# Transposing h and the last rows of x1 on TensorE instead of by DMA, and loading part of y earlier

### What is the reference?

```python
# layer 0: attention with adj added twice to the logits
q, k, v = x @ Wq.T + bq, x @ Wk.T + bk, x @ Wv.T + bv
a = q @ k.T / sqrt(512) + adj + adj
x1 = layernorm(x + softmax(a) @ v)
# layer 1: two graph convolutions through 128 features
h = relu(adj @ (x1 @ W1) + b1)          # y = x1 @ W1, 4096x128
out = layernorm(x1 + adj @ (h @ W2) + b2)
```

### What was edited?

h stays fp32 after its relu; TensorE transposes it into PSUM with an identity (four 128x128 transposes a chunk, after half step 4 of the next chunk), and ScalarE and VectorE split it from PSUM straight to its place, at half step 5. The last x1 rows are transposed in the same way at half step 8 of the first chunk (the earlier 31 blocks still go by DMA). Three pieces of y (256 KB each) are loaded in the last three steps of attention instead of with the first units.

```diff
+H_AT, H_OUT_AT = 4, 5
+X1_LAST = 8
+Y_EARLY = 3
...
+            def load_y(kb):
+                sp.wait_ge(p_qk, TAIL + 2)
+                for i in range(2):
+                    sp.wait_ge(d_y[i], 16 * len(range(i, Y_DRAM, 2)))
+                sp.dma_start(y_hl[:, TW * kb:TW * (kb + 1), :, :].rearrange("p t two f -> p t (two f)"),
+                             y_dram[TW * kb:TW * (kb + 1)].rearrange("t p n -> p t n")).then_inc(d_unit[kb], 16)
+
             def load_first_unit(kb):
-                if kb < Y_DRAM // TW:
...
+                if Y_EARLY <= kb < Y_DRAM // TW:
+                    load_y(kb)
...
+                if 0 <= s - (NS - Y_EARLY) < Y_EARLY:
+                    load_y(s - (NS - Y_EARLY))
...
             store_x1(NT - 1)
-            transpose_x1(NT - 1)
...
-            def transpose_h(c):
-                sp.wait_ge(a_h, c + 1)
-                sp.wait_ge(v_h, c + 1)
-                sp.dma_start_transpose(h_blocks[:, c, :, :], h_split[c % 2]).then_inc(d_h[c % 2], 16)
-
-            h_done = 0
             for l in range(KB + 2, len(loads)):
-                while h_done < NC and loads[l][3] > NB * (h_done + 1) + 4:
-                    transpose_h(h_done)
-                    h_done += 1
                 load_unit(l)
...
             def y_rows(r):
-                pe.wait_ge(d_x1t, 16 * (r + 1))
+                if r < NT - 1:
+                    pe.wait_ge(d_x1t, 16 * (r + 1))
+                else:
+                    pe.wait_ge(a_x1, NT)
+                    pe.wait_ge(v_xl, NT)
...
+            def last_x1_transposes():
+                pe.wait_ge(v_x1, NT)
+                for k in range(KD):
+                    last = pe.transpose(x1t_bank[:, P * k:P * (k + 1)], xr[:, P * k:P * (k + 1)], ident)
+                last.then_inc(p_x1, 1)
+
+            def h_transposes(c):
+                pe.wait_ge(a_hs, TW * (c + 1))
+                if c < 2:
+                    pe.wait_ge(v_r, NT - 1 + c)
+                else:
+                    pe.wait_ge(a_h, c - 1)
+                    pe.wait_ge(v_h, c - 1)
+                for j in range(TW):
+                    last = pe.transpose(ht_bank[c % 2][:, P * j:P * (j + 1)], hs[c % 2][:, P * j:P * (j + 1)], ident)
+                last.then_inc(p_h, 1)
...
+                if n == 0 and b == X1_LAST:
+                    last_x1_transposes()
                 if n == 0 and b == Y_LAST[0]:
                     y_rows(NT - 1)
...
                     if conv == 1 and k == 0:
-                        pe.wait_ge(d_h[i % 2], 16 * (i // 2 + 1))
+                        pe.wait_ge(a_h, i + 1)
+                        pe.wait_ge(v_h, i + 1)
...
                 last.then_inc(p_unit, 1)
+                if 1 <= n <= NC and b == H_AT:
+                    h_transposes(n - 1)
...
+            def last_x1_hi():
+                act.wait_ge(p_x1, 1)
+                act.wait_ge(p_y, NT - 1)
+                act.activation(x1T[:, 0:KD, :], x1t_bank[:, :].rearrange("p (k n) -> p k n", n=P), ACT.Copy, scale=X1_UP).then_inc(a_x1, 1)
...
-                act.activation(h_split[c % 2][:, 0:CW], hs[c % 2], ACT.Copy).then_inc(a_h, 1)
+
+            def h_hi(c):
+                act.wait_ge(p_h, c + 1)
+                act.activation(h_part[:, c, 0, :], ht_bank[c % 2][:, :], ACT.Copy).then_inc(a_h, 1)
...
-                dve.tensor_tensor(h_split[c % 2][:, CW:2 * CW], hs[c % 2], h_split[c % 2][:, 0:CW], ALU.subtract).then_inc(v_h, 1)
+                dve.tensor_tensor(h_part[:, c, 1, :], ht_bank[c % 2][:, :], h_part[:, c, 0, :], ALU.subtract).then_inc(v_h, 1)
```

More of the change, by code:

```diff
@@ L215, in gnn_program @@
         h_flat = flat(xv[:, 6 * TW:8 * TW, :]).bitcast(F16)
-        h_blocks = h_flat.rearrange("p (c b f) -> p c b f", c=NC, f=F)
         h_hl = h_flat.rearrange("p (c two t f) -> p c two t f", c=NC, two=2, f=F)
+        h_part = h_flat.rearrange("p (c two n) -> p c two n", c=NC, two=2)
         slots = [xT[:, 2 + i, :, :, :].rearrange("p b c n -> p (b c n)") for i in range(6)]
@@ L225, in gnn_program @@
         hs = [ring[:, i, :] for i in range(2)]
-        h_split = [ring[:, 2 + i, :].bitcast(F16) for i in range(2)]
         z_f = [ring[:, 4 + i, :] for i in range(Z_RING)]
@@ L245, in gnn_program @@
         at_bank = bank[2:4]
+        ht_bank = bank[4:6]
+        x1t_bank = bank[7]
         d_small, d_bv, d_w1, d_b1, d_wv, d_wvt, d_late = (
@@ L261, in gnn_program @@
         d_unit = [sem(f"d_unit{i}") for i in range(SLOTS)]
-        d_h = [sem(f"d_h{i}") for i in range(2)]
         d_res = [sem(f"d_res{i}") for i in range(O_RING)]
         d_out = [sem(f"d_out{i}") for i in range(O_RING)]
-        p_pre, p_v, p_g, p_qk, p_pv, p_y, p_adj, p_unit, p_o = (sem("p_" + s) for s in "pre v g qk pv y adj unit o".split())
+        p_pre, p_v, p_g, p_qk, p_pv, p_y, p_adj, p_x1, p_unit, p_h, p_o = (
+            sem("p_" + s) for s in "pre v g qk pv y adj x1 unit h o".split())
         a_bias, a_xs, a_wv, a_m, a_w1, a_xt, a_v, a_gf, a_g, a_sum_s, a_exp, a_p, a_ah, a_x1, a_y, a_hs, a_h, a_z, a_o = (
@@ L374, in _ @@
             units_dram = at_dram.rearrange("(c r k) p n -> c k p r n", r=TW, k=KB)
-            def load_first_unit(kb):
-                if kb < Y_DRAM // TW:
[L378 to L382, removed]
+            def load_y(kb):
[4 more added lines that the diff above has]
+                             y_dram[TW * kb:TW * (kb + 1)].rearrange("t p n -> p t n")).then_inc(d_unit[kb], 16)
+            def load_first_unit(kb):
+                if Y_EARLY <= kb < Y_DRAM // TW:
+                    load_y(kb)
                 if kb < 6:
@@ L471, in _ @@
             store_x1(NT - 1)
-            transpose_x1(NT - 1)
             sp.dma_start(w2_s, w2[:, :]).then_inc(d_late, 16)
             sp.dma_start(b2_row, b2.rearrange("(o d) -> o d", o=1).broadcast_to([P, D])).then_inc(d_late, 16)
-            def transpose_h(c):
-                sp.wait_ge(a_h, c + 1)
-                sp.wait_ge(v_h, c + 1)
-                sp.dma_start_transpose(h_blocks[:, c, :, :], h_split[c % 2]).then_inc(d_h[c % 2], 16)
-            h_done = 0
             for l in range(KB + 2, len(loads)):
-                while h_done < NC and loads[l][3] > NB * (h_done + 1) + 4:
-                    transpose_h(h_done)
-                    h_done += 1
                 load_unit(l)
-            while h_done < NC:
-                transpose_h(h_done)
-                h_done += 1
         @block.tensor
@@ L836, in _ @@
             y_hi(NT - 2)
-            x1_hi(NT - 1)
+            last_x1_hi()
             def h_out(c):
@@ L845, in h_out @@
                 if c >= 2:
-                    act.wait_ge(v_h, c - 1)
+                    act.wait_ge(p_h, c - 1)
                 for i in range(TW):
@@ L850, in h_out @@
                                    bias=col["b1_s"], scale=inv_h[:, n:n + 1]).then_inc(a_hs, 1)
-                if c >= 2:
-                    act.wait_ge(d_h[c % 2], 16 * (c // 2))
-                act.wait_ge(a_hs, TW * (c + 1))
-                act.activation(h_split[c % 2][:, 0:CW], hs[c % 2], ACT.Copy).then_inc(a_h, 1)
+            def h_hi(c):
+                act.wait_ge(p_h, c + 1)
+                act.activation(h_part[:, c, 0, :], ht_bank[c % 2][:, :], ACT.Copy).then_inc(a_h, 1)
             def o_normalise(n):
@@ L892, in _ @@
                         z_out(n - NC - 1)
+                if 1 <= n <= NC and b == H_OUT_AT:
+                    h_hi(n - 1)
                 if conv == 1 and k == 0 and b == NB // 2:
@@ L1167, in x1_lo, with last_x1_lo @@
                 minus_hi(x1s[:, D:2 * D], xr[:, :], X1_UP, x1s[:, 0:D]).then_inc(v_xl, 1)
+            def last_x1_lo():
+                dve.wait_ge(a_x1, NT)
+                minus_hi(x1T[:, KD:2 * KD, :], x1t_bank[:, :].rearrange("p (k n) -> p k n", n=P), X1_UP, x1T[:, 0:KD, :]
+                         ).then_inc(v_xl, 1)
             def y_lo(r):
@@ L1231, in _ @@
             normalise(NT - 1)
-            x1_lo(NT - 1)
+            last_x1_lo()
             def o_stats(n):
@@ L1258, in _ @@
                     y_lo(NT - 1)
-                if 1 <= n <= NC and b == OUT_AT:
+                if 1 <= n <= NC and b == H_OUT_AT:
                     h_lo(n - 1)
```

### What does the profiler show before the change?

The page is one execution under the profiler, slowest core; times in us unless marked ns, Lnnn a source line. Parts: engine busy times, 40 slices in busy tenths (PEclk is TensorE's granted clock), DMA queues, the critical chain, the costliest instruction groups (busy, mean ns, idle before and its releaser), DMA issues.

```text
span 1957.3 us, 25846 instructions
## 1 busy us (share of the span) xinstructions
PE 1908.2 (97%) x8972; PEld 871.5 (45%) x8972; DVE 1069.8 (55%) x2033; ACT 857.3 (44%) x1853; POOL 114.9 (6%) x206
## 2 busy tenths in 40 slices
PE   6899999999999999999999999999999899999997
PEld 2344444444444444444444444444444444334443
DVE  6876556666666666666666666666666510001223
ACT  3554455555555555555554555555555401001112
POOL 0000000000000000000000000000000000002333
PEclk9999999999999999999999999999999999999999
DMA  8564499999999999999999999999999999999995
GB/s 246 143 128 107 89 232 220 229 225 227 234 225 220 228 225 233 228 222 226 225 226 229 223 230 225 220 233 228 230 231 214 220 353 361 367 315 384 394 394 194
DMA packets 814308, 468.94 MB, mean 240 GB/s; under 512 B 659424, under 2 KB 667104, under 8 KB 813920
## 3 DMA queue, kind: packets, MB, share of 16 engines
q1 hardware_dynamic: 804672, 450.49, 92.9%
q10 hardware_dynamic: 9504, 16.79, 2.3%
HBM read 223.09 MB, written 92.01 MB: 161 GB/s over the span
## 4 chain that ended last, share of the span: by engine, by line
PE 91%; DMA 4%; DVE 2%; SPq 1%; ACT 1%; issue 1%; POOL 0%; ACTq 0%; POOLq 0%; DVEq 0%
PE bank L497 14%; PE bank L499 14%; PE bank L498 14%; PE bank L580 11%; PE bank L582 11%; PE bank L581 11%; PE bank L663 5%; PE bank L664 5%; PE bank L665 5%; PE bank L631 1%; DMA xv<-at_dram 1%; DMA tsp<-tsp 1%; PE bank L504 1%; DMA adj_in<-at_dram 1%; SPq L480 0%
## 5 line engine op out<-in xcount | busy, mean ns | idle before, releaser
L770 ACT ACTIVATE tsp<-ring,sc 128x512 f16<-128x512 f32 x252 | 181.8, 722 | 624.1 <-DMA tsp<-tsp 623.7
L1104 DVE SCALAR_TENSOR_TENSOR ring<-bank,sc,adj_in 128x512 f32<-128x512 f32 x256 | 192.1, 750 | 390.9 <-PE bank L499 386.2
L580 PE MATMUL bank<-xv,tsp 128*128 128x512 f16 x1024 | 388.7, 380 | 8.4 <-DMA tsp<-tsp 6.7
L582 PE MATMUL bank<-xv,tsp 128*128 128x512 f16 x1024 | 388.9, 380 | 0.0
L581 PE MATMUL bank<-xv,tsp 128*128 128x512 f16 x1024 | 388.8, 380 | 0.0
L497 PE MATMUL bank<-xT,gT 128*128 128x512 f16 x1024 | 388.2, 379 | 0.0
L498 PE MATMUL bank<-xT,gT 128*128 128x512 f16 x1024 | 388.1, 379 | 0.0
L499 PE MATMUL bank<-xT,gT 128*128 128x512 f16 x1024 | 388.1, 379 | 0.0
L935 DVE SCALAR_TENSOR_TENSOR tsp<-adj_in,s_a,tsp 128x512 f16<-128x512 f32 x248 | 184.7, 745 | 57.3 <-ACT tsp L778 56.6
L935 DVE SCALAR_TENSOR_TENSOR tsp<-ring,sc,tsp 128x512 f16<-128x512 f32 x252 | 187.7, 745 | 6.5 <-ACT tsp L770 6.5
L762 ACT ACTIVATE ring<-ring,bias 128x512 f32<-128x512 f32 x256 | 181.0, 707 | 7.4 <-DVE bias L1121 7.4
(11 more groups left out here) (192 smaller groups left out, 2071.4 us busy)
## 6 DMA issues: line engine op xcount, KB each, us to landing
xv<-at_dram SPq DMA_DIRECT2D x66, 1024.0 KB, 13.6
adj_in<-in_adj SPq DMA_DIRECT2D x256, 256.0 KB, 3.3
at_dram<-tsp SPq DMA_DIRECT2D x248, 256.0 KB, 3.1
xT<-at_dram SPq DMA_DIRECT2D x21, 1024.0 KB, 15.8
adj_in<-at_dram SPq DMA_DIRECT2D x18, 1024.0 KB, 11.4
xv<-in_x SPq DMA_DIRECT2D x8, 1024.0 KB, 7.0
g_dram<-tsp SPq DMA_DIRECT2D x32, 256.0 KB, 4.0
gT<-g_dram SPq DMA_DIRECT2D x32, 256.0 KB, 3.7
```

Of the source, the lines that this page charges most:

```text
L580: pe.matmul(dst, ah, vh, start=(kb == 0 and j == 0), stop=False)
L582: last = pe.matmul(dst, al, vh, start=False, stop=(kb == KB - 1 and j == TW - 1))
L770: act.activation(p_split(e)[:, 0:BANK], p, ACT.Copy, scale=col[f"p_up{batch(TW * kb)}"]).then_inc(a_p, 1)
L1104: dve.scalar_tensor_tensor(t, s_bank[s % S_BANKS][:, :], col[f"k_l{batch(s // KB)}{batch(TW * (s % KB))}"], adj_in[:, s % AR, :], ALU.mult ...
```

### How long did it take before?

| | |
|---|---|
| time, median of 3 | 1957.34 us |
| the profiled execution | 1959.05 us, span 1957.3 us |
| granted TensorE clock, mean | 0.995 |
| TensorE busy | 1908.2 us (97% of the span) |
| VectorE / ScalarE / GpSimd busy | 1069.8 / 857.3 / 114.9 us |
| DMA | 468.94 MB, mean 240 GB/s |
| DMA transposes of h in the stage of the convolutions | 8, median 12.5 us from issue to landing |
| DMA transpose of the last x1 rows | 1, 7.6 us from issue to landing |
| loads of y from DRAM after 1560 us | 4 of 256 KB |
| TensorE waits for transfers in the first convolution | 7.4 us for unit loads, 2.7 us for the last x1 transpose |

### Did it help?

Faster: a run takes 0.71% less time than it did.

The changed kernel takes 1943.09 us (median of 4 runs, 1942.62 to 1944.54), the kernel before 1957.38 us (4 runs, 1957.14 to 1958.26): ratio 0.9929, 95% interval 0.9918 to 0.9941. The forecast was 1947 us and 1944 to 1952: the direction and the main place held, the gain was 4 us larger than said. The profiled execution took 1943.4 us, its span is 1941.6 us.

What follows compares the result with a forecast made beforehand. It took data, with DMA engines full, to hold up TensorE in the first convolution: 1957.3 - 15.5 (11 + 2.7 + 1.8) + 4.0 = 1946, taken as 1947 us for a little remaining starvation; 8 in 10 between 1944 and 1952.

Steps and rivals of the forecast that it cites:

- the main place: The first convolution, where TensorE was said to be held up by data; 15.5 us there should go.
- The main cause: First convolution: DMA transposes among the loads leave TensorE short of data, 11 us lost from 1660 to 1760 us.
- Reading hidden gaps by counting instructions: First convolution, 1660 to 1760 us: 413 instructions started against about 465 at undisturbed pace, so 11 us lost, 7.4 visible.
- the slow clock: Matmuls behind the wait for the last x1 rows run at half clock, 0.63 us instead of 0.38, costing 1.8 us.
- What a DMA transpose costs the loads: First convolution: 1.9 us of DMA time for each of nine transposes removed, 17 us in all, from 394 against 356 GB/s.
- The price of the new work: On TensorE: nine groups of four fp32 transposes added, 0.44 us a group, 4.0 us together.
- The allowance for remaining starvation: First convolution: sum of 1946 taken as 1947 us, since the loads then only just keep pace with the matmuls.
- The early loads of y: 0.8 MB of y loads moved ahead of the first convolution, 2 us of DMA time removed from it.
- The strongest way to the other side: Early y loads delay last attention steps, 1.8 us in each of eight; added 4 us on top: 1962 us; slower: 0.03.

### Why the direction and the main place were right, and the size was 4 us short

**The main cause.** In the first convolution TensorE was short of data, because DMA transposes sat among the 1 MB unit loads; with them on TensorE it never waits there. From the first matmul of the first convolution to the first one with W2 the kernel took 209.4 us, of which 193.6 are matmuls (894 of 0.2158 us, and y of the last rows); after, 197.5 us, of which 197.6 are matmuls and transposes. Moving h alone brought 201.4 us, moving the last x1 rows too 197.6 us. h's DMA transposes had cost 11.5 us of this stretch and their replacement costs 3.5; putting eight DMA transposes back into the load queue of the changed kernel, with nothing waiting for them, made it 9.2 us longer.

**Reading hidden gaps by counting instructions: right.** The forecast read 7.4 us of visible idle time as 11 us lost, since 413 instructions started in 100 us where the pace was 465, and added 2.7 us for x1 and 1.8 us for the slow clock: 15.5 us. Lost were 15.8 us. The parts are less clean than the sum: a second trace of the kernel before had no slow clock and lost 15.6 us, as the loads set its pace. With only h moved to TensorE, where the loads no longer did, the wait for x1 cost 2.4 us and the slow clock behind it 1.9.

**What a DMA transpose costs the loads: too small, without effect on the sum.** The forecast called the DMA engines full and read 1.9 us of their time a transpose from the fall of the rate, which leaves out the transpose's own bytes. By bytes of the loads it was about 2.3 us each in the shared queue and 0.9 us with eight unused transposes in ScalarE's queue. While the rate fell the engines were not full: six tenths busy in 1.5 us slices of the kernel before, two to three tenths with eight unused transposes in the loads' queue of the changed kernel. The term did not enter the sum, because the gain was capped by what TensorE had lost.

**The price of the new work: right.** Nine groups of four transposes at 0.44 us were put at 4.0 us; the traces show 0.43 to 0.44 us a group, and 197.6 us by count against 197.5. The Trainium skill, "VectorE: DVE Perf Modes", section "Rules for kernel authors", has the same preference: a 128x128 transpose goes to TensorE if PSUM can take the result; this case's numbers agree.

**The allowance for remaining starvation: wrong, 1.2 us.** The forecast raised its sum of 1945.8 to 1947 us because the loads would only just keep pace. No wait for a unit is left, and there was lead to spare: this window of the changed kernel (us, busy and count of PE, PEld, DVE, ACT, POOL, clock, DMA share, GB/s) shows TensorE full while the transfers rest for want of a free slot: the SyncE queue waits 20.7 us for TensorE to free one.

```profile
1720.00:1740.00 20.00, 20.00 (x96) 9.32 (x95) 0.69 (x1) 2.10 (x5) 0.00 (x0) 1.00 0.47 174
```

**The early loads of y: the step that failed, about 2 us.** The forecast counted them as 2 us of DMA time given to the first convolution, where it held that the transposes alone freed more than TensorE lacked, so they added nothing to the sum; for the end of attention it named them only as a risk and put a gain there at nothing. It was the reverse. In the kernel before, the three pieces had been issued at 1542.7, 1548.9 and 1557.6 us, all before the first convolution began at 1571.1. In the first convolution they are worth 0.1 us (197.6 without, 197.5 with). At the end of attention they had stood in the SyncE queue between the last DMA transposes of P, the attention weights: with y late, TensorE waited 3.2 to 4.4 us for those after 1545 us in four traces, with y early 0.4 to 1.5 us in four others; 0.7 us of that was paid back just before, so 2.1 us net. Loading y early and changing nothing else gave a ratio of 0.9990 (0.9982 to 0.9999), 2.0 us with an interval from 0.2 to 3.5. In that kernel the stretch from the first convolution to the first W2 matmul kept its length (209.1 us). That less idle time of TensorE ahead of it also leaves the loads less time to get ahead would explain this, but was not tried.

**The sum with the measured terms:** -15.8 + 4.0 - 2.1 = -13.9 us; measured -14.3 us by the medians, -13.9 us by the ratio. The profiled spans differ by 15.7 us, because the first trace of the kernel before had about 2 us of chance near its start: 213 instructions from 200 to 250 us, against 224 in a second trace of the same kernel, which also began the first convolution at 1569.0 us and not 1571.1, and whose span is 1954.9 us and not 1957.3. The interval of the ratio reaches from 11.5 to 16.1 us of gain, so the remainder of some tenths means nothing.

**The strongest way to the other side** (attention held up by the early loads by 1.8 us in each of eight steps, and the added 4 us on top, put at 1962 us) did not occur: the waits just behind the early loads grew by 0.7 us in all. Its sum was wrong as well: 1957.3 + 8 x 1.8 + 4.0 is 1976 us.

### To carry to other kernels

Where large loads set the pace, ask what else stands in their queue: here a small DMA transpose cost more than its bytes, and since TensorE did it for 0.44 us that paid even on a nearly full TensorE. When loads move, look at both ends, at the stage they leave, where other transfers had waited behind them, as well as at the one that they feed. Compare a count of instructions with their pace, since gaps shorter than a matmul's shown duration are not in the idle time; and take a second trace before explaining 2 us in 1957.

### What had not been expected of the hardware

- **A DMA transpose costs the loads far more in their own queue.** Three 128x1024 fp16 transposes (256 KB each) in 60 us took the rate from 387 to 354 GB/s in the SyncE queue, and from 387 to 382 in ScalarE's. The loads alone fell from 23.16 MB to 22.09 MB beside ScalarE's queue, and in the shared queue to 21.23 - 0.79 = 20.44 MB, an estimate that takes the transposes' bytes from ScalarE's queue. At 387 GB/s that is 0.9 and 2.3 us of loads for each transpose, where a plain 256 KB is 0.7 us. So a transpose's price is no fixed amount of DMA time: in a queue of its own it was little more than its bytes, and in the loads' queue, with unused transposes, most of it was a hole of some 1.5 us in which the rate fell to 45 to 73 GB/s. The real transposes of h took as much: 21.32 MB in the SyncE queue of the kernel before, h's included, with the rate at 165 to 215 GB/s in two slices of 1.5 us for each. Why the transfers nearly stop there stays open. The Trainium skill, "Advanced Engine Details and Errata", section "X-Bar Transpose (TRN2)", has transpose DMAs as fast as regular ones; in the loads' queue these were not.
- **The issuing engine matters.** With eight unused DMA transposes added to the changed kernel, issuing one held the SyncE queue for 7.8 us among the loads, and ScalarE's for 1.25 us. The time was 1952.51 us from SyncE and 1947.25 us from ScalarE; by the ratios to the kernel before (0.9977 and 0.9952) the difference is 4.9 us, and so is that of the stretch from the first convolution to the first W2 matmul. The Trainium skill, "DMA: Bandwidth & Descriptors", section "Issuing engines are not separate DMA queues", says that starting DMAs on several engines saves only the time it takes to start them, usually little beside the DMA. Here the rate of the loads differs as well, and the measurement decides. How the loss divides between the held queue and the transfers' order within it was not tried; the two also differ a little in when in a chunk a transpose is issued.
- **The half clock behind a wait is not certain.** After the wait for x1 (2.3 to 2.7 us) the matmuls took 634 ns in the first trace of the kernel before (1.2 GHz granted), and 379 ns in the second. With y alone and with h alone moved, waits of 2.4 us were followed by 634 ns again, so three of the four traces with such a wait have it.
